# A two-layer transformer block on eight cores: everything behind the first attention put into one program over chunks of 512 tokens

## Chip, cores and metric

The kernel runs on the 8 cores of one Trainium2 chip. Each core works on one sequence of the batch of eight (2048 tokens of width 1024), and no core talks to another. The metric is the device time of the slowest core in microseconds; lower is better.

## The reference, cut to what is computed

Two pre-norm layers follow each other on the residual `x` of a sequence.

```python
x = x + L0_attn(layernorm(x))    # 16 heads of 64, softmax over all 2048 keys, Wqkv, Wo
x = x + L0_ffn(layernorm(x))     # 1024 -> 4096 -> 1024, exact gelu, weights made ternary
x = x + L1_attn(layernorm(x))    # 16 heads, q and k of 16 features, v of 64
x = x + L1_ffn(layernorm(x))     # silu(x Wg) * (x Wu), 1024 -> 3072 -> 1024, int weights / 127
```

The second attention has no softmax. With the feature map f(x) = [1, x / d^(1/4), vec(x x^T) / (sqrt(2) sqrt(d))], d = 16, its weights are the products f(q)·f(k), kept where the key is not later than the query, and each row is divided by its sum:

```python
A = jnp.tril(jnp.einsum('bhnf,bhmf->bhnm', qf, kf))
y = jnp.einsum('bhnm,bhme->bhne', A, v)
z = 1.0 / (jnp.einsum('bhlf,bhlf->bhl', qf, jnp.cumsum(kf, axis=2)) + EPS)
out = (y * z[..., None]) ... @ Wo
```

For one query and one key f(q)·f(k) = 1 + s/4 + (s/4)^2/2 with s = q·k. Up to a factor, which the division takes out, that is (s + 4)^2 + 16.

## The kernel before, in words

The residual lies transposed, features on partitions. A dense product of one chunk of 512 tokens and 128 output features is a **group**: 8 matmuls of 128x512 (one per 128 input features) into one PSUM bank, then one eviction. All weights are bf16 on chip; a DMA issued by POOL (GpSimd) converts float32 or int32 on the way.

- **Start** (L250 to L431): the first LayerNorm and the projections of the first pair of heads.
- **First attention** (`attn_pe`, `attn_act`, `attn_dve`, `attn_pool`, `attn_sp`, L501 to L845): 32 blocks b (8 pairs of heads by 4 chunks of queries), each of 16 steps. A step is two score matmuls (L510), one exp over 128x1024 on ACT (L642) and two value matmuls (L527); between them PE runs `fill`, the projections of the next pair. DVE (VectorE) takes a block's output out (`take_out`, L682), and SP passes its denominators through DRAM and back as reciprocals (den, DT, rden, RB; L814 to L835), after which `normalize` (L692, L693) writes `Y`. Meanwhile DVE makes `w1` and `w2` ternary in 128 slabs that POOL loads three ahead (L788) and stores as bf16 in DRAM (L806).
- **End of that program** (L626, L773): the product with `Wo`; SP reloads the residual `x`, 8 MB, into the resident tile `X` (L818).
- Then one program (a `Block`, with all engines meeting at its end) after another: `ln_phase` (L854: statistics by matmuls with a matrix of 1/1024, then apply), the first feed-forward (L1032, L1046) in two halves of 1024 tokens, `ln_phase`, the projections of the second attention (L1147, L1159, L1170), **the second attention as a recurrence** (`lin_pe`, `lin_act`, `lin_dve`, L1262 to L1440), `proj_phase` (L958), `ln_phase`, the second feed-forward (L1495, L1501, L1515), and one DMA of `X` to the output (L1592).

The recurrence takes 256 tokens of one head as a unit; there are 128 units, two heads in turn. A unit builds the 273 features of its keys and queries on DVE (L1394, L1409), transposes them on PE (L1272), multiplies scores inside the chunk (L1293, L1295), updates a state (L1300), reads the state (L1320 to L1324) and divides by the sum with Ln and Exp on ACT (L1362, L1364) and a broadcast by PE (L1280). Every step of a unit waits for another engine.

Of the kernel before, what the change touches and what calls it, by code (L numbers as in the profile page):

```python
# [17 lines left out]
D = 1024  # L18
# [18 lines left out]
def _col_chunk(a, ncols):  # L37
    k, m = a.shape
    t = a.reshape(k // 128, 128, m // ncols, ncols).transpose(2, 0, 1, 3)
    return np.ascontiguousarray(t)  # L40


def host_prepare(inputs):
# [24 lines left out]
    H["wd1"] = _col_chunk(np.asarray(inputs["L1_ffn_w_down"], np.int32).T, 128)
# [12 lines left out]
def build_program(T=2048):  # L81
    NT = T // 512
    NTT = T // 128
    NCH = T // 256
    TCH = T // 2
    NTCH = 2
    NCOL = TCH // 512
    NKT = T // 128
    NFB0 = FF // 512
    NFB1 = HID1 // 512  # L90
# [20 lines left out]
    dram["out"] = nc.dram_tensor("out", [128, NFC * T], F32, kind="ExternalOutput").ap()
    dram["w1b"] = nc.dram_tensor("w1b", [NFC, 128, FF], BF16, kind="Internal").ap()
    dram["w2b"] = nc.dram_tensor("w2b", [NK0, 128, D], BF16, kind="Internal").ap()
# [19 lines left out]
    IDN = sbuf("IDN", [128, 128], BF16)  # L133
# [18 lines left out]
    X = sbuf("X", [128, NFC * T], F32)  # L152


    place = [nc.sbuf_base - 4 * NFC * T]
# [11 lines left out]
    assert place[0] == nc.sbuf_base  # L167
    o_y = place[0]
    Y = at("Y0", NFC * T, BF16)
# [16 lines left out]
    XB = [at(f"XB{i}", NFC * 512, BF16, o_y + i * 2 * NFC * 512) for i in range(NT)]  # L186
    XSQ = [at(f"XSQ{i}", NFC * 512, BF16, o_w + i * 2 * NFC * 512) for i in range(2)]
# [5 lines left out]

    def xs(c, tc):
        return X[:, c * T + tc * 512: c * T + tc * 512 + 512]

# [245 lines left out]
    d_xr = [sem(f"d_xr{i}") for i in range(NT)]  # L442
# [11 lines left out]
    o_mm = sem("o_mm")  # L454
    o_ev = sem("o_ev")
# [31 lines left out]
    with ExitStack() as ps:  # L487
# [3 lines left out]
        w1q = dram["w1"].rearrange("c p (q f) -> c q p f", f=1024)  # L491
        w1bq = dram["w1b"].rearrange("c p (q f) -> c q p f", f=1024)

        def slab(w, s):
            return w1q[s // 4, s % 4] if w == 0 else dram["w2"][s]

        def slab_b(w, s):
            return w1bq[s // 4, s % 4] if w == 0 else dram["w2b"][s]


        def attn_pe(e):  # L501
# [30 lines left out]
            def fill(b):  # L532
# [4 lines left out]
                for j, (kind, a) in enumerate(FILL[b]):  # L537
# [47 lines left out]
                    else:  # L585
                        e.wait_ge(d_wo0, 16)
# [1030 lines left out]
```

## Time and profile before

| | |
|---|---|
| median of 3 runs | 2946.01 us (2942.69 to 2946.5) |
| span of the profiled execution, slowest core (core 7) | 2935.8 us |
| spans of the eight cores | 2905.1 to 2935.8 us |
| PE busy | 2337.9 us (80%) |
| ACT busy | 1223.2 us (42%) |
| DVE busy | 1114.3 us (38%) |
| mean granted TensorE clock, core 7 | 0.833 |
| instructions | 35309 |

The profiled execution has a span, from its first to its last instruction, and no device time of its own; the median of the runs is 10.2 us above that span. PE is TensorE, and "busy" counts a matmul from its start to its modelled end, so that overlapping matmuls look longer than the pitch at which they follow each other. The granted clock is a share of 2.4 GHz; 0.50 is 1.2 GHz.

### The profile page before, as it was taken

The numbers are of one execution on the slowest core, as the hardware profiler recorded it, in microseconds if no ns is written. First come the engines' busy times: TensorE is split into PE (matmuls) and PEld (weight loads), VectorE is DVE, ScalarE is ACT, GpSimd is POOL, SyncE is SP. The second block draws the span as 40 slices with busy tenths as digits, with TensorE's granted clock in tenths as the row PEclk, the third lists the DMA queues.
The fourth block names the chain that finished last, engine by engine and source line by source line (L and its number), as shares of the span: only waits on it lengthen the run. The fifth ranks groups of instructions, "written<-read, shape, count | busy, mean of one in ns | idle before, by whom it ended". The sixth has DMA issues, their size and how long they took to land. (4 is left out here: it accounts for less than half of the span.)

```text
span 2935.8 us, 35309 instructions; the slowest of 8 cores (2905.1 to 2935.8 us)
## 1 busy us (share of the span) xinstructions
PE 2337.9 (80%) x11156; PEld 1001.6 (34%) x11156; DVE 1114.3 (38%) x2056; ACT 1223.2 (42%) x1734; POOL 166.4 (6%) x271
## 2 busy tenths in 40 slices
PE   4888887878883769999985976666666849999996
PEld 1222222222221324444432633334333314444442
DVE  3444445445553330000022255555555343413420
ACT  1467655667782133113122145565555431111110
POOL 1010111111111000000000000000000000010000
PEclk8899988889887889999997965555555879999998
DMA  8133434534346032332212010000000045575527
GB/s 101 51 105 98 133 101 140 123 105 125 113 142 211 10 72 86 72 72 72 54 33 43 1 30 1 1 1 1 1 1 1 1 63 74 87 83 61 87 22 157
DMA packets 209425, 200.90 MB, mean 68 GB/s; under 512 B 130592, under 2 KB 177696, under 8 KB 208736
## 3 DMA queue, kind: packets, MB, share of 16 engines
q0 software_dynamic: 107328, 139.48, 23.4%
q1 hardware_dynamic: 101920, 59.16, 7.9%
q8 instruction: 99, 1.62, 0.2%
q14 instruction: 78, 0.64, 0.1%
HBM read 228.76 MB, written 25.43 MB: 87 GB/s over the span
## 5 line engine op out<-in xcount | busy, mean ns | idle before, releaser
L642 ACT ACTIVATE P<-S,NEGC 128x1024 bf16<-128x1024 f32 x512 | 551.4, 1122 | 234.7 <-PE S L510 208.3
L527 PE MATMUL G<-P,V 128*128 128x512 bf16 x1024 | 334.5, 411 | 5.8 <-DVE TU L682 4.8
L510 PE MATMUL S<-QP,KP 64*128 64x512 bf16 x1024 | 214.7, 414 | 35.4 <-ACT P L642 27.0
L1032 PE MATMUL PH<-XLNA,W1S 128*128 128x512 bf16 x1024 | 223.5, 382 | 15.2 <-DMA W1S<-w1b 14.1
L1046 PE MATMUL PH<-HSB,W2S 128*128 128x512 bf16 x1024 | 221.3, 379 | 2.1 <-ACT HSB L1057 2.1
L1495 PE MATMUL PGU<-XLN,WGS 128*128 128x512 bf16 x768 | 183.1, 382 | 26.4 <-DMA WUS<-wu 26.4
L1280 PE MATMUL PZB<-Z,ONES_B 1*64 1x256 bf16 x128 | 49.6, 387 | 174.8 <-DVE Y L1419 174.8
L1076 DVE TENSOR_TENSOR X<-X,TF 128x512 f32<-128x512 f32 x32 | 22.1, 692 | 434.1 <-ACT TF L1066 434.1
L1501 PE MATMUL PGU<-XLN,WUS 128*128 128x512 bf16 x768 | 182.7, 381 | 0.0
L1528 ACT ACTIVATE SGT<-PGU 128x512 bf16<-128x512 f32 x96 | 57.3, 597 | 269.7 <-PE PGU L1495 269.7
L1515 PE MATMUL PDN<-HH,WDS 128*128 128x512 bf16 x768 | 166.2, 379 | 2.9 <-DVE HH L1548 2.3
L1032 PEld LDWEIGHTS PH<-XLNA,W1S 128*128 128x128 bf16 x1024 | 100.6, 98 | 138.1 <-issue 19.0
L1356 ACT ACTIVATE QFM<-PTR 128x768 bf16<-128x768 bf16 x112 | 90.7, 810 | 135.4 <-PE PTR L1272 135.4
L510 PEld LDWEIGHTS S<-QP,KP 64*128 64x128 bf16 x1024 | 53.5, 94 | 270.0 <-issue 269.5
L1057 ACT ACTIVATE HSB<-PH,B 128x512 bf16<-128x512 f32 x128 | 87.9, 687 | 132.5 <-PE PH L1032 132.4
L1046 PEld LDWEIGHTS PH<-HSB,W2S 128*128 128x128 bf16 x1024 | 100.0, 98 | 123.4 <-issue 3.0
L1545 DVE TENSOR_TENSOR TT<-SGT,PGU 128x512 bf16<-128x512 bf16 x96 | 66.0, 687 | 189.7 <-ACT SGT L1528 189.7
L1419 DVE TENSOR_TENSOR Y<-YT,PZB 64x256 bf16<-64x256 bf16 x128 | 53.0, 414 | 171.9 <-ACT YT L1335 171.3
L1495 PEld LDWEIGHTS PGU<-XLN,WGS 128*128 128x128 bf16 x768 | 75.4, 98 | 118.2 <-issue 28.6
L1515 PEld LDWEIGHTS PDN<-HH,WDS 128*128 128x128 bf16 x768 | 74.9, 98 | 94.2 <-issue 4.3
L1501 PEld LDWEIGHTS PGU<-XLN,WUS 128*128 128x128 bf16 x768 | 75.5, 98 | 91.9 <-issue 2.2
L1066 ACT ACTIVATE TF<-PH,B 128x512 f32<-128x512 f32 x32 | 22.0, 687 | 201.5 <-PE PH L1046 201.5
(208 smaller groups left out, 3263.3 us busy)
## 6 DMA issues: line engine op xcount, KB each, us to landing
WSL<-w POOLq DMA_DIRECT2D x128, 512.0 KB, 4.7
W1S<-w1b SPq DMA_DIRECT2D x16, 1024.0 KB, 5.2
W2S<-w2b SPq DMA_DIRECT2D x16, 1024.0 KB, 6.6
WGS<-wg POOLq DMA_DIRECT2D x12, 1024.0 KB, 9.6
WUS<-wu POOLq DMA_DIRECT2D x12, 1024.0 KB, 13.9
WDS<-wd POOLq DMA_DIRECT2D x16, 768.0 KB, 8.2
RB<-rden SPq DMA_DIRECT2D x64, 128.0 KB, 4.3
w1b<-WTB POOLq DMA_DIRECT2D x32, 256.0 KB, 4.0
```

The costliest lines, as they stand in the source:

```text
L510: m = e.matmul(S[:, (i % 2) * 1024 + aa * 512: (i % 2) * 1024 + aa * 512 + 512], KP[pr % 2][64 * aa:64 * aa + 64, kt * 128:(kt + 1) * 128] ...
L527: m = e.matmul(G[b % 2][:, aa * 512:(aa + 1) * 512], V0[:, v0:v0 + 128], P[i % 4][:, aa * 512:(aa + 1) * 512], start=(kt == 0), stop=(kt = ...
L642: e.activation(P[i % 4][:, :], S[:, (i % 2) * 1024:(i % 2) * 1024 + 1024], AF.Exp, bias=NEGC[pr % 2][:, 0:1]).then_inc(s_exp, 1)
L1032: i = e.matmul(PH1[:, (g % 4) * 512:(g % 4) * 512 + 512], W1S[fb % 2][:, c * 512 + fi * 128: c * 512 + fi * 128 + 128], XLN[:, x0: x0 + 51 ...
L1046: i = e.matmul(PH1[:, (g % 2) * 512:(g % 2) * 512 + 512], W2S[dcc % 2][:, k * 128:(k + 1) * 128], HSB[:, k * TCH + col * 512: k * TCH + co ...
L1057: e.activation(HSB[:, fidx * TCH + col * 512: fidx * TCH + col * 512 + 512], PH1[:, (g % 4) * 512:(g % 4) * 512 + 512], AF.Gelu, bias=B1[: ...
L1356: e.activation(QFM[j % 3].rearrange("p (c t f) -> p t c f", c=3, t=2), PTR.rearrange("p (t c f) -> p t c f", t=2, c=3), AF.Copy).then_inc( ...
L1495: i = e.matmul(PGU[:, (g % 2) * 512:(g % 2) * 512 + 512], WGS[fb % 2][:, c * 512 + fi * 128: c * 512 + fi * 128 + 128], XLN3[:, c * T + x0 ...
L1501: i = e.matmul(PGU[:, 1024 + (g % 2) * 512: 1024 + (g % 2) * 512 + 512], WUS[fb % 2][:, c * 512 + fi * 128: c * 512 + fi * 128 + 128], XLN ...
L1515: i = e.matmul(PDN[:, (n % 2) * 512:(n % 2) * 512 + 512], WDS[dcc % 2][:, k * 128:(k + 1) * 128], HH[:, k * TCH + col * 512: k * TCH + col ...
L1528: e.activation(SGT[:, :], PGU[:, (g % 2) * 512:(g % 2) * 512 + 512], AF.Sigmoid, scale=Q127).then_inc(g_sig, 1)
L1545: e.tensor_mul(TT1[:, :], SGT[:, :], PGU[:, (g % 2) * 512:(g % 2) * 512 + 512])
```

## The change

The start and the 512 steps of the first attention stay. Three things change there: its product with `Wo` and the reload of `x` leave the program; POOL gets 27 more DMAs (`cast_weights`), one in each of the first 27 blocks, each of which copies 128x4096 (or 128x3072) weights from DRAM to DRAM and makes them bf16; and `X` is no longer resident.

Everything behind it is one program, the **tail**. `order_of_work` writes one list of tokens, `SEQ`, and each engine walks that list and does its part of each token:

- a unit of dense work is 8 matmuls of 128x512 (`eight`), tokens W0, F0a, F0b, QK, V, W1, G, U, F1b, by chunk of 512 tokens;
- the second attention is direct: S is one step of scores (up to two key tiles of 128 by 512 queries into 1024 columns of PSUM), ACT squares it (L1263), DVE adds 16 and masks the diagonal, P multiplies with the values two units later. There are 320 steps: 192 full ones of two times 512 columns, and for each of 64 heads and chunks one of 512+384 and one of 256+128. They are spread between the dense units at rates of 0.45 to 1.2 steps per unit;
- a pair of heads ends with its denominators through DRAM, as in the first attention, here on POOL's queue (DN, DL, DS, RB) with RC and NM on DVE; 32 pairs;
- the residual lives in DRAM. Each of the 128 pieces of 128x512 is loaded (XL), added to by DVE and stored (XS) through a ring of 6 tiles; POOL issues both. The last stage stores to the output;
- the 12 LayerNorms of one chunk each are tokens C (copy and square of a piece on ACT), ST (16 matmuls), LE (Ln and Exp on ACT), AP (apply on DVE);
- SP does nothing but load 172 slabs of weights, 128 rows of 8 KB (6 KB for F1b), into a ring of 5.

PSUM: two banks for the dense units, two pairs for scores, two for outputs.

```diff
+            def cast_weights(k):
+                if k < 7:
+                    e.dma_start(dram["wsb"][k], dram["wsf"][k]).then_inc(d_pc, 16)
...
+                if n % 4 == 1:
+                    cast_weights(n // 4)
...
-            for g in range(NFC * NT):
-                tc, fc = divmod(g, NFC)
...
-                    m = e.matmul(S[:, (g % 4) * 512:(g % 4) * 512 + 512],
-                                 WO0[:, c * 1024 + fc * 128: c * 1024 + fc * 128 + 128],
...
-                            X.rearrange("p (c t) -> p c t", c=NFC)[:, :, tc * 512:(tc + 1) * 512],
-                            dram["x"].rearrange("p (c t) -> p c t", c=NFC)[
...
+        for kind, c in (("W0", 0), ("W0", 1), ("W0", 2), ("F0a", 0), ("F0b", 0), ("F0a", 1),
+                        ("F0b", 1), ("QKV", 0)):
+            stage(kind, c)
+        attention(0, 0.45)
+        for kind, c in (("F0a", 2), ("W0", 3), ("QKV", 1), ("F0b", 2)):
+            stage(kind, c)
+        attention(1, 0.85)
+        stage("F0a", 3, (8, "W1", 0))
+        stage("QKV", 2)
+        stage("F0b", 3)
+        attention(2, 1.1)
+        stage("F1a", 0, (8, "W1", 1))
+        stage("QKV", 3)
+        stage("F1b", 0)
+        attention(3, 1.2)
+        stage("F1a", 1, (16, "W1", 2))
+        for kind, c in (("F1b", 1), ("F1a", 2), ("W1", 3), ("F1b", 2), ("F1a", 3), ("F1b", 3)):
+            stage(kind, c)
...
+                    for kt, q0, nq, col in segs:
+                        i = e.matmul(PS[u % 2][:, col:col + nq],
+                                     KF[:, (h // 8) * T + kt * 128: (h // 8) * T + kt * 128 + 128],
+                                     QM[w % NQM][:, q0:q0 + nq], start=True, stop=True)
...
+                    e.activation(AB[u % NAB][:, 0:size], PS[u % 2][:, 0:size], AF.Square,
+                                 bias=CB[:, 1:2]).then_inc(a_q, 1)
...
+                    i = e.tensor_scalar_add(a[:, 0:size], a[:, 0:size], 16.0)
...
+                    if m >= NXP:
+                        e.wait_ge(d_xs[m % NXP], 16 * (m // NXP))
...
+                    e.dma_start(XP[m % NXP][:, :], src).then_inc(d_xl[m % NXP], 16)
...
+            for n, src in enumerate(SLAB_SRC):
+                if n >= NWR:
+                    e.wait_ge(mm, SLAB_END[n - NWR])
+                e.dma_start(WR[n % NWR][:, 0:src.shape[-1]], src).then_inc(d_wr[n % NWR], 16)
```

How PE's order moves, in the second attention. Before, one unit of the recurrence (PG scores, PST state, PZB broadcast, PTR transposes, PY outputs); nothing else is on PE until the last unit is done:

```order
L1293 MATMUL PG<-RHQ,KF 128x256 [waits u_bld,u_sev,u_sq]
L1295 MATMUL PG<-RHQ,KF 128x128
L1300 MATMUL PST<-V,KFB_1 128x65 x6
L1280 MATMUL PZB<-Z_1,ONES_B 64x256 [waits u_z,u_out]
L1272 MATMUL PTR<-IDN,QFTK 128x128 [waits u_qft,u_qfm]
L1272 MATMUL PTR<-IDN,QFTK 128x128 x5
L1314 MATMUL PY<-ASB,V 65x256 [waits u_a,u_out]
```

Now, in a stretch of the feed-forward (PD is a dense unit, PS the scores, PY the outputs of the second attention):

```order
L1180 MATMUL PS<-QM_8047,KF 128x512 [waits a_q]
L1180 MATMUL PS<-QM_8047,KF 128x512
L1103 MATMUL PD<-XLN_8024,WR_8044 128x512 [waits ev1,d_wr3]
L1103 MATMUL PD<-XLN_8024,WR_8044 128x512 x7
L1196 MATMUL PY<-AB_8050,V_8039 65x512 [waits a_e,a_m]
L1196 MATMUL PY<-AB_8050,V_8039 65x512
L1180 MATMUL PS<-QM_8047,KF 128x512 [waits a_q]
L1180 MATMUL PS<-QM_8047,KF 128x384
L1103 MATMUL PD<-XLN_8024,WR_8044 128x512 [waits ev0,d_wr3]
L1103 MATMUL PD<-XLN_8024,WR_8044 128x512 x7
```

Between two steps of attention there is now a dense unit that waits for its own bank and its slab alone.

How ACT's order moves, at a LayerNorm. Before, the LayerNorm is a program of its own, and the gelus have another:

```order
L901 ACTIVATE lnMB_1<-lnPM_1 128x512 [waits y_st,y_app]
L902 ACTIVATE lnU_1<-lnPM_1 128x512
L904 ACTIVATE lnW_1<-lnW_1,CB 128x512 [waits y_w]
L906 ACTIVATE lnR_1<-lnW_1 128x512
L936 UNCONDITIONAL_BRANCH
L1106 UNCONDITIONAL_BRANCH [waits barrier_Pool_Activation_PE_DVE_SP_release]
L1057 ACTIVATE HSB<-PH,B 128x512 [waits f_mm] x64
```

Now it stands among the gelus (HB) of the chunk before it in the list:

```order
L1241 ACTIVATE SQ<-XP_8031 128x512
L1208 ACTIVATE HB<-PD,B 128x512 [waits mm] x2
L1247 ACTIVATE MEAN<-PD 128x512 [waits mm,l_ap2]
L1248 ACTIVATE MSQ<-PD 128x512
L1208 ACTIVATE HB<-PD,B 128x512 [waits mm]
L1253 ACTIVATE VAR<-VAR,CB 128x512 [waits ev0]
L1255 ACTIVATE RSTD<-VAR 128x512
L1208 ACTIVATE HB<-PD,B 128x512 [waits mm] x28
```

The gelu behind RSTD is the eviction that frees a bank for PE, and it now stands behind Ln and Exp.

How the residual's DMAs move. Before, SP reloads all of `X` in four DMAs, between the last denominators' store and their load (den, DT and rden are the denominators on their way):

```order
L814 DMA den<-TU 1x512 [waits po_ev]
L815 DMA den<-TU 1x512
L818 DMA X<-x 128x8x512 x4
L825 DMA DT<-den 128x8 [waits d_dn,s_rc]
L828 DMA rden<-DT 128x8 [waits s_rc]
```

Now POOL loads and stores single pieces (XP is a tile of the ring, xr the residual in DRAM), a load behind the store of the same tile:

```order
L1381 DMA xr<-XP_8033 128x512 [waits ev1]
L1374 DMA XP_8031<-x 128x512 [waits d_xs1,x_c]
L1381 DMA xr<-XP_8034 128x512 [waits ev0]
L1374 DMA XP_8032<-x 128x512 [waits d_xs2,x_c]
L1381 DMA xr<-XP_8035 128x512 [waits ev1]
L1374 DMA XP_8033<-x 128x512 [waits d_xs3,x_c]
```

The reload no longer stands ahead of the denominators, and each load now waits for a store.

## Rows read from the trace of the kernel before

**Rows 1.** Windows by stage, core 7: stretch, length, busy per engine, clock, DMA share, GB/s.

```profile
core 7: us, PE busy (x) PEld busy (x) DVE busy (x) ACT busy (x) POOL busy (x), PEclk, DMA share, GB/s
115.00:906.00 791.00, 657.54 (x2774) 185.38 (x2774) 383.89 (x463) 554.61 (x527) 109.36 (x205) 0.90 0.42 122
922.00:966.00 44.00, 0.00 (x0) 0.00 (x0) 2.02 (x5) 0.00 (x0) 0.00 (x0) 0.50 0.68 197
1019.00:1070.00 51.00, 19.46 (x64) 7.26 (x64) 29.66 (x17) 25.16 (x21) 0.00 (x0) 0.72 0.08 23
1070.00:1520.00 450.00, 444.84 (x2048) 200.65 (x2048) 21.83 (x32) 111.20 (x161) 0.00 (x0) 0.99 0.31 73
1520.00:1588.00 68.00, 19.94 (x64) 7.43 (x64) 30.20 (x18) 25.16 (x21) 1.62 (x3) 0.67 0.27 46
1705.00:2283.00 578.00, 379.50 (x2416) 226.23 (x2416) 331.60 (x1125) 339.77 (x737) 0.03 (x1) 0.50 0.02 5
2343.00:2407.00 64.00, 20.53 (x64) 7.56 (x64) 29.62 (x16) 24.77 (x21) 6.35 (x6) 0.67 0.28 37
2407.00:2912.00 505.00, 500.87 (x2304) 225.84 (x2304) 153.70 (x224) 77.70 (x129) 37.22 (x34) 0.99 0.56 71
2912.00:2936.00 24.00, 0.00 (x0) 0.00 (x0) 0.48 (x1) 0.00 (x0) 0.00 (x0) 0.56 0.89 350
```

**Rows 2.** Chain that ended last: start us, length us, what.

```profile
2389.52 17.48 DMA WUS<-wu
2413.70 1.73 PE PGU L1495 x8
```

**Rows 3.** Groups by line, ACT: busy us, mean ns | idle before, releasers.

```profile
L642 ACT ACTIVATE P<-S,NEGC 128x1024 bf16<-128x1024 f32 x512 | 551.4, 1122 | 234.7 <-PE S L510 208.3 <-DVE NEGC L763 26.1
L1057 ACT ACTIVATE HSB<-PH,B 128x512 bf16<-128x512 f32 x128 | 87.9, 687 | 132.5 <-PE PH L1032 132.4
L904 ACT ACTIVATE lnW<-lnW,CB 128x512 f32<-128x512 f32 x12 | 8.7, 722 | 20.5 <-DVE lnW L927 20.5
L906 ACT ACTIVATE lnR<-lnW 128x512 bf16<-128x512 f32 x12 | 7.6, 630 | 0.8
L902 ACT ACTIVATE lnU<-lnPM 128x512 f32<-128x512 f32 x12 | 7.1, 590 | 0.0
L1057 ACT ACT_TABLE_LOAD x1 | 1.3, 1283 | 13.4 <-PE PH L1032 13.4
```

**Rows 4.** Groups by line, DVE.

```profile
L671 DVE TENSOR_SCALAR TMP<-WSL,THRV 128x1024 bf16<-128x1024 f32 x64 | 48.3, 755 | 9.2 <-DMA WSL<-w 4.5 <-issue 4.4
L773 DVE SCALAR_TENSOR_TENSOR X<-S,BO,X 128x512 f32<-128x512 f32 x32 | 23.8, 750 | 29.7 <-PE S L626 29.4 <-issue 0.2
L931 DVE TENSOR_TENSOR XLN<-XLN,lnR 128x4096 bf16<-128x4096 bf16 x8 | 18.3, 2292 | 1.2 <-issue 0.2
```

**Rows 5.** Waits in the first attention (115 to 906): total us, times, longest.

```profile
DVE Y L692 <- DMA RB<-rden: 44.3, 15, 5.7
PE G L551 <- DVE TU L682: 36.6, 13, 5.4
```

**Rows 6.** Timeline, end of the first attention: start us, length, instruction [idle before].

```profile
906.13 1.23 DVE L682 COPY TU<-G 128x1024 f32<-128x1024 f32 x1 [0.16 <-issue]
919.53 0.68 DVE L692 TENSOR_TENSOR Y<-TU,RB 64x512 bf16<-64x512 f32 x1 [2.08 <-DMA RB<-rden]
921.08 1.22 DVE L682 COPY TU<-G 128x1024 f32<-128x1024 f32 x1 [0.16 <-issue]
923.04 20.61 SPq L818 DMA_DIRECT2D X<-x  x4
```

**Rows 7.** DMA issues: KB each, median us from issue to landing.

```profile
W1S<-w1b SPq DMA_DIRECT2D x16, 1024.0 KB, 5.2
WUS<-wu POOLq DMA_DIRECT2D x12, 1024.0 KB, 13.9
w1b<-WTB POOLq DMA_DIRECT2D x32, 256.0 KB, 4.0
```

More of the change, by code:

```diff
@@ L151, in build_program @@
     THRV = sbuf("THRV", [128, 2], F32)
-    X = sbuf("X", [128, NFC * T], F32)
-    place = [nc.sbuf_base - 4 * NFC * T]
+    o_base = -(-nc.sbuf_base // 32) * 32
+    place = [o_base]
     def at(name, cols, dt, off=None):
@@ L441, in build_program @@
     d_wo0 = sem("d_wo0")
-    d_xr = [sem(f"d_xr{i}") for i in range(NT)]
+    d_pc = sem("d_pc")
     s_s = sem("s_s")
@@ new lines, in build_program @@
+    NXP, NWR, NAB, NYU, NQM = 6, 5, 4, 4, 3
+    HEADS = 16 * NT
+    place[0] = o_base
+    XLN = [at(f"XLN{i}", NFC * 512, BF16) for i in range(3)]
+    SQ = at("SQ", NFC * 512, BF16)
+    MEAN = at("MEAN", 512, BF16)
+    RSTD = at("RSTD", 512, BF16)
+    MSQ = at("MSQ", 512, F32)
+    VAR = at("VAR", 512, F32)
+    XP = [at(f"XP{i}", 512, F32) for i in range(NXP)]
+    QC = [at(f"QC{i}", 1024, BF16) for i in range(2)]
+    KF = at("KF", 2 * T, BF16)
+    assert place[0] <= o_y
+    place[0] = o_y
@@ new lines, in build_program @@
+    V1 = at("V1", NTT * 1040, BF16)
+    HB = at("HB", 32 * 512, BF16)
+    WR = [at(f"WR{i}", 4096, BF16) for i in range(NWR)]
+    Y1 = at("Y1", NFC * 512, BF16)
+    QM = [at(f"QM{i}", 512, BF16) for i in range(NQM)]
+    AB = [at(f"AB{i}", 1024, BF16) for i in range(NAB)]
+    YU = [at(f"YU{i}", 512, F32) for i in range(NYU)]
+    RB1 = at("RB1", 1024, F32)
+    DT1 = [at(f"DT1{i}", 8, F32) for i in range(2)]
+    SG = [at(f"SG{i}", 512, BF16) for i in range(2)]
+    assert place[0] <= nc.sbuf_usable_end, place[0]
@@ new lines, in build_program, with steps_of @@
+    v1 = V1.rearrange("p (t h f) -> p t h f", t=NTT, h=16)
+    def steps_of(t):
+        full = [[(2 * i, 0, 512, 0), (2 * i + 1, 0, 512, 512)] for i in range(2 * t)]
+        return full + [[(4 * t, 0, 512, 0), (4 * t + 1, 128, 384, 512)],
+                       [(4 * t + 2, 256, 256, 0), (4 * t + 3, 384, 128, 256)]]
+    STEPS = [(16 * t + h, s, i == len(steps_of(t)) - 1)
+             for t in range(NT) for h in range(16) for i, s in enumerate(steps_of(t))]
+    FIRST = [next(u for u, s in enumerate(STEPS) if s[0] == w) for w in range(HEADS)]
@@ new lines, in build_program @@
+    M_OF = {m: key for key, m in PIECE.items()}
+    LN_OF = {}
+    for tok in SEQ:
+        if tok[0] == "C":
+            LN_OF[M_OF[tok[3]][:2]] = tok[1]
+    USER = {}
+    for (kind, c), n in LN_OF.items():
+        last = {"F0b": ("V", c, 1, 3), "W1": ("U", c, 23), "W0": ("F0a", c, 31)}[kind]
+        USER[n] = GROUP[last] + 1
+    LN_FOR = {("F0a", c): LN_OF["W0", c] for c in range(NT)}
+    LN_FOR |= {("QKV", c): LN_OF["F0b", c] for c in range(NT)}
+    LN_FOR |= {("F1a", c): LN_OF["W1", c] for c in range(NT)}
@@ new lines, in build_program @@
+    AFTER = {"W0": 0, "F0b": 1, "W1": 2}
+    BEFORE = {"F0b": "W0", "W1": "F0b", "F1b": "W1"}
+    d_wr = [sem(f"d_wr{i}") for i in range(NWR)]
+    d_xl = [sem(f"d_xl{i}") for i in range(NXP)]
+    d_xs = [sem(f"d_xs{i}") for i in range(NXP)]
+    d_dn1 = sem("d_dn1")
+    d_dt1 = sem("d_dt1")
+    d_rs1 = sem("d_rs1")
+    d_rb1 = sem("d_rb1")
+    mm = sem("mm")
+    ev = [sem("ev0"), sem("ev1")]
+    x_c = sem("x_c")
+    l_un = sem("l_un")
+    l_rs = sem("l_rs")
+    l_ap = sem("l_ap2")
```

1270 lines of the change are left out of this document (519 added, 751 removed).

## The prediction

> **What bounds the kernel now.** I read the windows by stage first, then the chain of waits, the groups by line, the waits of the first attention, and the timeline of its end.
>
> The windows [rows 1] show two kinds of stage. In the feed-forwards PE is busy for 445 of 450 us and 501 of 505 us at a clock of 0.99, so there PE itself is the limit. Behind the first attention the other stages leave PE waiting: the recurrence takes 578 us with PE busy for 380 of them, all at a clock of 0.50, which is the 1.2 GHz level; the three LayerNorm programs take 51, 68 and 64 us for 64 matmuls each; 44 us pass without a matmul while `X` is reloaded; and 24 us store the output. These come to 829 us of the 2030 us between the last value matmul of the first attention (906) and the end. In the chain of waits [rows 2] the reader is to see the price of a dense unit: 8 matmuls in 1.73 us, so 0.216 us each at 2.4 GHz. The groups of ACT and DVE [rows 3, 4] give durations for the new work. The timeline [rows 6] shows what happens at 906: DVE is a block behind, and one pass of denominators, from copying an output to multiplying it, takes 13.4 us (906.13 to 919.53).
>
> The sum is made in the profiled execution: its span is 2935.8 us, the median of the runs is 10.2 us above, and I add those 10.2 at the end.
>
> **What the change removes.** The recurrence, the LayerNorm programs, the reload, the output store and the meetings of engines between programs all go. So does every instruction of the old stages, and I cost the whole stretch behind 906 anew.
>
> **PE's work in the tail.** Dense matmuls of 128x512: W0 256, F0a 1024, F0b 1024, QK 128, V 256, W1 256, G and U 1536, F1b 768, statistics 12 x 16 = 192; together 5440 x 0.216 = 1175 us. Attention: 192 full steps x 4 matmuls x 0.216 = 166 us; 64 pairs of diagonal steps with 2 x 1280 columns, 2.5 matmuls' worth each way, 64 x 5 x 0.216 = 69 us. Together **1410 us** if PE never waits and has its full clock. The attention is therefore not hidden: it is 235 us of PE in the place of 578.
>
> **The other engines have room.** ACT by its rows [rows 3]: gelu 128 x 0.687 = 88; silu 96 and QK 16, at 0.59 each, 66; token C 96 x 2 x 0.59 = 113; squares 192 x 1.122, 64 of 896 columns at about 1.0 and 64 of 384 at about 0.6, 318; LayerNorm 12 x (2 x 0.59 + 0.722 + 0.630) = 30; table loads 24 x 1.283 = 31. That is 646 us. DVE [rows 4]: 128 additions, 32 V copies and 96 U products at up to 0.75, 192; 12 applies as two passes of 2.29, 55; 320 additions of 16 at no more than 0.755, 242; masks, queries, outputs and normalising about 160. That is 650 us. Neither reaches half of 1410, and the evictions run beside PE's next unit in the other bank. If that cover went, PE would wait for each eviction.
>
> **Edge at the front.** The last output is copied at 921.08 [rows 6]. The reload that now sits between its denominators' store and load is gone, so the pass should take about 14.8 us, as from the one at 906.13 to the end of its two products: tail at 936. First slab in 5.2 us [rows 7]: first matmul at **941**. The start of the product with Wo, which used to run at 906, is lost with it.
>
> **Casts beside the first attention.** 27 copies of 1 MB or less, one per block of 791/32 = 24.7 us. POOL issues a cast ahead of the slab three later; that slab is wanted some three quarters of a block later, 18.5 us. A 1 MB converting load landed in 13.9 us [rows 7], at worst 17.5 [rows 2], so slabs should be in time. But the small DMAs of the denominators share the 16 DMA engines, busy at 0.42 [rows 1]; DVE already waits for them in 15 blocks, 3.0 us each, and PE waits 36.6 us for DVE's copies [rows 5]. Below: 0. Above: 3.0 us in each of 27 blocks, 81. Most of a wait is hidden by the three steps before a block's fill, so I take **12**.
>
> **LayerNorm among gelus.** Ln and Exp need another table than gelu or silu. From the end of a unit ACT does its gelu 0.687, table 1.283, Ln 0.722, Exp 0.630, table 1.283 and the next gelu 0.687: 5.3 us. PE meets that bank again 3.46 us (two units) on, so it waits 1.8, with handovers 2.5: 12 x 2.5 = **30**. Bounds: 0 where no gelu follows, and 12 x 5.3 = 63. The rows show a load alone, 1283 ns, at the start of a program, where there is nothing to drain. By the Trainium skill ("ScalarE: Activation LUTs", What ACT_TABLE_LOAD costs) each switch also drains for about 1.38 us: by that the wait would be 4.6 us and the sum 25 us higher, which no run here has shown.
>
> **The residual through DRAM.** In the W stages a piece comes every 1.73 us and brings 262 KB in, 262 KB out and a quarter of a slab. The reload moved 197 GB/s at a DMA share of 0.68, so 290 GB/s at full share; the first feed-forward's weights 73 at 0.31, so 235; the output 350 at 0.89, so 393 [rows 1]. A unit then needs between 2.0 us (all at 393) and 1.81 + 1.11 = 2.9 us. W0 of chunks 0 to 2 stand in a row, 24 units and two statistics, 48.4 us of PE: between 0 and 22 us short, I take **15**. The other five W stages have 14 to 21 us of PE for 8 units, against 23: 0 to 26 us, and the rings are full when they begin, so **15**. In F0b and F1b a piece comes only every 6.9 or 5.2 us, which hides a load and a store of 4.0 each [rows 7]; without that cover each piece would cost its 4.0.
>
> **Denominators in the tail.** A pass takes 13.4 us and is given nine units, 15.6 us at least and over 20 where steps stand between. What queues behind a late one is serious: RC and NM stand in DVE's order, ahead of evictions. **10** (bounds 0 and 96, below).
>
> **The rest.** PE's gaps let the clock fall for a while: **15** (0 to 142, below). The 128 diagonal matmuls of 128 columns are priced by their columns, 0.054 each; at a full pitch each they would cost 21 more, so between 0 and 21: **8**. The last addition and a store of 4.0 [rows 7]: **5**, in place of 24.
>
> Sum: 941 + 12 + 1410 + 30 + 15 + 15 + 10 + 15 + 8 + 5 = 2461 us of span, + 10 = **2471 us**.
>
> **Rivals.**
>
> *The clock stays below full.* In the first attention, with waits between steps, it is 0.90, and 0.50 in the recurrence [rows 1]. For it: the tail has the same kind of steps. Against: between two steps stands a unit that waits only for its bank, and the stages made of such units have 0.99. At 0.90 the 1410 us grow by 157 in place of 15: **2613**.
>
> *DVE waits for denominators.* POOL's queue is strictly in order, and a den DMA can stand behind an XL that waits for a 4.0 us store. If each of 32 pairs costs the 3.0 us that such waits cost now and PE feels it all, 96 in place of 10: **2557**. For it: DVE waits there in 15 of 32 blocks today [rows 5]. Against: nine units of slack. The Trainium skill ("SBUF — State Buffer", SBUF: two separate sides) says that DMAs from POOL cannot have their descriptors written while DVE runs in a mode that uses two ports. At up to 0.755 us for each of a pair's five DMAs a pass would take 17.2 us, more than the nine units at their shortest. No row separates it; it speaks for this rival.
>
> *Casts slow the first attention* by the upper bound, 81 in place of 12: **2540**.
>
> *Slower than before: casts block POOL's queue.* Slabs come behind the casts. A cast that takes longer than 18.5 us holds up the next block's ternary pieces, and with them DVE's evictions and PE. Break-even lies at (2946 - 2471)/27 = 17.6 us more, so at a cast of 36 us. At 45 us: 2471 - 12 + 27 x 26.5 = **3174**. For it: no row shows DRAM to DRAM. Against: 36 us is twice the worst converting load of that size [rows 2].
>
> That the change doesn't do what it says is excluded by the order of PE, which shows dense units between the steps.
>
> **How the numbers follow.** My forecast 0.65 (its own range 2395 to 2535), the clock 0.10, denominators 0.13, casts 0.08, slower 0.04. The range 2395 to 2600 holds the forecast's case, denominators and casts, and leaves out the clock's and the slow case. Below 2395 nearly every wait would have to vanish (941 + 1410 + 5 + 10 = 2366). A measurement here tells apart about 0.2%, 6 us; faster by more 0.95, within it 0.01, slower by more 0.04.
>
> **What would show it.** Right: first tail matmul near 941 + 12, a tail of some 1500 us with PE's units 1.73 us apart and a clock of 0.97 or more; PE idle before units mostly for ACT at LE and for DVE in W0. Wrong: first attention over 860 us (casts); DVE idle for RB or DT more than 60 us (denominators); DVE idle for XP in F0b (residual); clock at 0.90.

## The result and the profile after

| | before | after |
|---|---|---|
| median of the runs | 2946.26 us | 2635.84 us (2622.02 to 2731.25) |
| ratio of the runs | | 0.8941, 95% interval 0.8903 to 0.898 |
| profiled execution, time | | 2643.88 us |
| its span, slowest core | 2935.8 us (core 7) | 2642.3 us (core 2) |

The kernel is faster, by 310 us; 2471 was forecast, and the time is outside the range, 36 us above its upper end. In the tables of this section and the next, a median can hold a disturbed run; the ratios leave such runs out, and where the two differ the ratio is what counts.

The windows of core 2 after the change, with the columns of [rows 1]: the first attention, the first three W stages, and the rest of the tail in four stretches.

```profile
core 2: us, PE busy (x) PEld busy (x) DVE busy (x) ACT busy (x) POOL busy (x), PEclk, DMA share, GB/s
115.00:1076.00 961.00, 682.04 (x2781) 187.96 (x2780) 385.02 (x466) 556.39 (x529) 125.55 (x232) 0.82 0.55 127
1112.00:1194.00 82.00, 57.60 (x224) 22.58 (x222) 27.20 (x39) 30.42 (x53) 22.09 (x41) 0.89 0.78 260
1200.00:1500.00 300.00, 292.25 (x1356) 132.37 (x1355) 45.90 (x81) 99.36 (x148) 21.03 (x39) 0.99 0.50 171
1500.00:1600.00 100.00, 87.23 (x391) 38.75 (x390) 41.66 (x92) 36.84 (x56) 21.46 (x40) 0.91 0.49 160
1600.00:2400.00 800.00, 770.23 (x3687) 362.56 (x3685) 339.81 (x748) 416.51 (x501) 129.46 (x238) 0.99 0.44 145
2400.00:2642.00 242.00, 226.83 (x1052) 102.50 (x1050) 50.89 (x79) 38.17 (x61) 25.27 (x47) 0.98 0.50 172
```

The tail is what it was meant to be: PE is busy almost throughout, at a clock of 0.98 to 0.99 outside two short stretches. The first row is the surprise. Nearly the same number of matmuls (2781 against 2774) took 791 us before [rows 1] and takes 961 now, at a clock of 0.82 in place of 0.90. In the profiled executions the change gained 464 us behind the first attention (2030 before, 1566 now) and gave back 170 inside it, where the only new work is 27 DMAs with one semaphore; the ternary slabs and some tiles also lie elsewhere in memory.

The waits in that stretch, 115 to 1110 us, that answer to [rows 5]: total us, times, longest. TU is the tile into which DVE copies a block's output, and G the PSUM tile that the copy frees.

```profile
DVE Y L674 <- DMA RB<-rden: 205.8, 29, 13.9
PE G L549 <- DVE TU L664: 140.0, 13, 15.3
PE G L566 <- DVE TU L664: 28.0, 7, 8.7
PE G L525 <- DVE TU L664: 4.0, 1, 4.0
DVE TMP L653 <- DMA WSL<-w: 2.8, 4, 0.8
```

DVE's wait for the broadcast reciprocals was 44.3 us in 15 blocks and is 205.8 in 29, so 7.1 us at a time in 29 of 32 blocks. PE's waits for the copies queued behind it (TU) grew from 47.1 us (36.6 [rows 5], and two smaller ones) to 172.0. A table of PE's other waits adds 18.1 us (27.0 to 45.1) for exponentials, and its busy time grew by 24.5 us, since nearly the same matmuls ran at a lower clock. 124.9 + 18.1 + 24.5 is 167.5 of the 170 us. The weight slabs are not late: DVE waits 2.8 us for them in all.

The DMA issues, with the columns of [rows 7]:

```profile
WSL<-w POOLq DMA_DIRECT2D x128, 512.0 KB, 6.9
RB<-rden SPq DMA_DIRECT2D x64, 128.0 KB, 6.3
wsb<-wsf POOLq DMA_DIRECT2D x7, 1024.0 KB, 9.2
wgb<-wg POOLq DMA_DIRECT2D x6, 1024.0 KB, 10.9
wub<-wu POOLq DMA_DIRECT2D x6, 1024.0 KB, 10.6
wdb<-wd POOLq DMA_DIRECT2D x8, 768.0 KB, 8.4
DT<-den SPq DMA_DIRECT2D x32, 4.0 KB, 1.7
rden<-DT SPq DMA_DIRECT2D x32, 4.0 KB, 6.3
```

A cast lands in 8.4 to 10.9 us (medians of the four groups), which is quick. But the 4 KB store of the reciprocals took 1.4 us before, and 6.3 now; the 128 KB broadcast 4.3, and 6.3 now. The reading of the denominators (DT) is as it was, 1.7.

One block shows how. Timeline of the changed kernel, 920 to 946 us, all engines, most rows left out: start us, length, instruction [idle before].

```profile
920.92 0.86 POOL L766 DMA_DIRECT2D wdb<-wd  x1
...
923.22 0.20 DVE L668 RECIPROCAL DT<-DT 128x8 f32<-128x8 f32 x1 [0.19 <-issue]
923.50 0.34 SPq L808 DMA_DIRECT2D rden<-DT  x1
...
932.49 0.45 SPq L813 DMA_DIRECT2D RB<-rden  x1
932.99 0.72 SPq L815 DMA_DIRECT2D RB<-rden  x1
942.40 0.68 DVE L674 TENSOR_TENSOR Y<-TU,RB 64x512 bf16<-64x512 f32 x1 [11.83 <-DMA RB<-rden]
943.10 0.69 DVE L675 TENSOR_TENSOR Y<-TU,RB 64x512 bf16<-64x512 f32 x1
943.94 1.23 DVE L664 COPY TU<-G 128x1024 f32<-128x1024 f32 x1 [0.16 <-issue]
...
945.32 0.59 PE L549 MATMUL G<-XLN,WQP 128*128 128x512 bf16 x1 [15.32 <-DVE TU L664]
```

The cast leaves POOL 2.6 us ahead of the reciprocals' store (2.1 to 6.5 us in 26 of the 27 blocks with a cast). SP holds the broadcast until that store has landed, 8.9 us later. By then the cast has landed too (9.3 us after its issue, at 930.2); the broadcast shares the engines with two slabs and two stores of POOL and takes 8.5 us. In every 2 us from 922 to 940 the DMA share is 0.92 or more, so I read these waits as waits for the engines; no run separates them from waits for memory. DVE stands still for 11.83 us, copies the output last of all, and PE, which needs that tile of PSUM for its fill pieces, has waited 15.32. The clock follows: it is 1.00 from 930 to 932, just behind the last matmul, 0.50 (1.2 GHz) from 934 to 948, and 1.00 again from 950. The same pair of value matmuls is busy 0.60 us at 929.39 and 1.04 us at 946.38.

The tail, PE's waits from 1106 us to the end (its largest rows, and one smaller):

```profile
PE PD L1103 <- DMA WR<-wsb: 36.5, 1, 36.5
PE PD L1103 <- DVE XP L1280: 23.2, 12, 8.9
PE PS L1180 <- DVE QM L1323: 13.6, 3, 10.9
PE PY L1196 <- DVE AB L1336: 10.9, 10, 3.5
PE PD L1103 <- ACT HB L1208: 7.0, 6, 2.3
PE PD L1103 <- ACT MSQ L1248: 5.0, 2, 2.5
PE PD L1166 <- DVE XP L1280: 3.0, 2, 2.6
```

The first row is the edge, which ends with the first tail matmul at 1111.88. The rest, with the rows left out, come to 78.8 us. From 1111.88 to 2642.3 the tail took 1530 us; the prediction's terms for it make 1508 (1410 + 30 + 15 + 15 + 10 + 15 + 8 + 5).

### The profile page after: what moved, and what is told of

Read it like the earlier page. It is cut to its first block, busy times and chain, and to the rows that moved or that the text cites. A ratio compares the mean times of both kernels' runs of the same rounds, so it can differ in the third digit from the quotient of the medians.

```text
span 2642.3 us, 32105 instructions; the slowest of 8 cores (2566.9 to 2642.3 us)
## 1 busy us (share of the span) xinstructions
PE 2184.8 (83%) x9764; PEld 875.0 (33%) x9764; DVE 956.7 (36%) x1564; ACT 1201.6 (45%) x1385; POOL 362.1 (14%) x670
## 4 chain that ended last, share of the span: by engine, by line
PE 44%; DMA 8%; issue 2%; DVE 2%; ACT 1%; DVEq 1%; POOL 0%; ACTq 0%; POOLq 0%; SPq 0%
PE PD L1103 22%; PE PD L1156 11%; PE PY L1196 4%; PE PS L1180 4%; DMA xr<-XP 2%; DMA RB<-rden 2%; DMA rden<-DT 2%; PE PD L1166 1%; PE PD L1131 1%; DMA den<-YU 1%; DMA DT<-den 1%; DMA XP<-x 1%; DVEq L1312 0%; DVE XLN L1314 0%; DVEq L1333 0%
## 5 line engine op out<-in xcount | busy, mean ns | idle before, releaser
L1103 PE MATMUL PD<-XLN,WR 128*128 128x512 bf16 x2688 | 616.3, 381 | 16.5 <-ACT HB L1208 7.0
L1263 ACT ACTIVATE AB<-PS,CB 128x1024 bf16<-128x1024 f32 (+1 forms) x320 | 311.6, 985 | 314.1 <-PE PS L1180 313.7
L1156 PE MATMUL PD<-HB,WR 128*128 128x512 bf16 x1792 | 403.5, 380 | 1.3 <-DVE XP L1284 1.3
L1103 PEld LDWEIGHTS PD<-XLN,WR 128*128 128x128 bf16 x2688 | 261.0, 98 | 330.0 <-issue 30.5
L508 PE MATMUL S<-QP,KP 64*128 64x512 bf16 x1024 | 220.7, 426 | 52.9 <-ACT P L624 45.1
L1331 DVE TENSOR_SCALAR AB<-AB 128x1024 bf16<-128x1024 bf16 (+1 forms) x320 | 123.7, 387 | 376.9 <-ACT AB L1263 375.8
L1156 PEld LDWEIGHTS PD<-HB,WR 128*128 128x128 bf16 x1792 | 174.8, 98 | 208.5 <-issue 4.8
L1180 PE MATMUL PS<-QM,KF 128*128 128x512 bf16 (+3 forms) x640 | 166.3, 349 | 14.4 <-DVE QM L1323 13.6
L1196 PE MATMUL PY<-AB,V 128*65 128x512 bf16 (+3 forms) x640 | 164.9, 348 | 14.8 <-DVE AB L1336 10.9
L1103 PE MATMUL PD<-Y,WR 128*128 128x512 bf16 x512 | 124.5, 396 | 58.1 <-DMA WR<-wsb 36.5
L1240 ACT ACTIVATE XLN<-XP 128x512 bf16<-128x512 f32 x96 | 60.1, 626 | 185.9 <-DVE XP L1282 114.9
L1208 ACT ACTIVATE HB<-PD,B 128x512 bf16<-128x512 f32 x128 | 87.5, 687 | 115.3 <-PE PD L1103 115.2
```

The costliest lines, as they stand in the source:

```text
L508: m = e.matmul(S[:, (i % 2) * 1024 + aa * 512: (i % 2) * 1024 + aa * 512 + 512], KP[pr % 2][64 * aa:64 * aa + 64, kt * 128:(kt + 1) * 128] ...
L1103: i = e.matmul(PD[g % 2][:, :], W[:, c * 512 + fi * 128: c * 512 + fi * 128 + 128], xln[:, c * 512: c * 512 + 512], start=(c == 0), stop=( ...
L1156: i = e.matmul(PD[g % 2][:, :], W[:, k * 128:(k + 1) * 128], HB[:, k * 512: k * 512 + 512], start=(k == 0), stop=(k == nk - 1))
L1180: i = e.matmul(PS[u % 2][:, col:col + nq], KF[:, (h // 8) * T + kt * 128: (h // 8) * T + kt * 128 + 128], QM[w % NQM][:, q0:q0 + nq], star ...
L1196: i = e.matmul(PY[w % 2][:, q0:q0 + nq], V1[:, kt * 1040 + h * 65: kt * 1040 + h * 65 + 65], AB[u % NAB][:, col:col + nq], start=(FIRST[w] ...
L1208: e.activation(HB[:, f * 512: f * 512 + 512], PD[g % 2][:, :], AF.Gelu, bias=B1[:, f:f + 1]).then_inc(ev[g % 2], 1)
```

## The experiments

Theory, after the result: the casts cost what they cost because a cast is under way on the DMA engines, or has just held up what stands there, when the small transfers of the denominators need them, and DVE's order turns that lateness into PE's. Rivals: the new layout of the first attention or of memory makes it slow; casts cost by their bytes at any moment; the tail hides further errors. DVE's waits for RB and DT below are of each run's first attention. For the denominators each block has one chain: outputs copied, their last row stored (den), read as 128x8 (DT), inverted on DVE behind a chosen slab of the ternary work, stored (rden), broadcast (RB), multiplied.

| run | median us | ratio to before (95%) | RB wait | DT wait |
|---|---|---|---|---|
| after | 2635.84 | 0.8941 (0.8903 to 0.898) | 205.8 | 3.3 |
| e1_casts_alone | 3138.38 | 1.0515 (1.0484 to 1.0545) | 197.5 | none |
| e2_no_casts | 2477.64 | 0.8408 (0.8376 to 0.8441) | 60.1 | 7.1 |
| e3_cast_late | 2533.66 | 0.859 (0.8569 to 0.861) | 90.6 | 18.6 |
| e4_cast_quarters | 2562.24 | 0.8698 (0.8651 to 0.8745) | 116.0 | 14.8 |
| e5_late_early_recip | 2505.43 | 0.8533 (0.8516 to 0.8549) | 26.0 | 69.2 |
| e6_early_recip | 2504.77 | 0.8521 (0.8501 to 0.8542) | 72.9 | 19.9 |
| e7_cast_first | 2527.34 | 0.8595 (0.8552 to 0.8638) | 80.0 | 34.8 |
| e8_cast_first_early | 2617.81 | 0.858 (0.8531 to 0.8629) | 25.7 | 137.4 |
| e9_early_ring7 | 2632.02 | 0.8497 (0.8461 to 0.8534) | not compared | not compared |
| e10_no_casts_early | 2443.52 | 0.832 (0.8295 to 0.8344) | 14.4 | 15.0 |
| e11_cast_second_early | 2490.24 | 0.8493 (0.847 to 0.8515) | 52.2 | 27.4 |

### The casts alone, in the kernel before

```diff
+    dram["spare"] = nc.dram_tensor("spare", [27, 128, 4096], BF16, kind="Internal").ap()
...
+                if n % 4 == 1 and n // 4 < 27:
+                    e.dma_start(dram["spare"][n // 4], dram["w1"][n // 4 % 8]).then_inc(d_pc, 16)
...
+            e.wait_ge(d_pc, 16 * 27)
```

> The kernel before with 27 copies of the same size added to POOL's queue at the places where the change has its casts (float32 to bf16, DRAM to DRAM, result unused), and nothing else of the change. Theory: the casts' traffic holds up the small DMAs of the denominators (rden, RB), DVE waits for them at the end of a block, and that wait goes through to the end: 2946 + 160 = about 3105 us, DVE's wait for RB near 205 us. Rival (the slabs' new layout and the new DRAM tensors slow the first attention, not the casts): 2946 us, DVE's wait near 44 us.

It is slower by 5.15%, 152 us, with nothing else changed but that all 27 casts are of 1 MB, where the change has eight of 768 KB. Its waits and its DMA issues:

```profile
DVE Y L694 <- DMA RB<-rden: 197.5, 29, 14.9
PE G L553 <- DVE TU L684: 137.2, 13, 14.9
```

```profile
RB<-rden SPq DMA_DIRECT2D x64, 128.0 KB, 4.9
rden<-DT SPq DMA_DIRECT2D x32, 4.0 KB, 9.6
spare<-w POOLq DMA_DIRECT2D x27, 1024.0 KB, 12.8
```

The first attention ends at 1070.3 us here, at 1075.0 in the change and at 906.3 in the kernel before: the casts by themselves make nearly the whole loss. For the layout some 7 us are left, since the next run, without casts, ends it at 913.2.

### The change without its casts

```diff
-                if n % 4 == 1:
-                    cast_weights(n // 4)
...
+                if kind not in ("F0a", "F0b"):
+                    j = len(SLAB_SRC) % 8
+                    src = dram["w2b"][j][:, 0:src.shape[-1]]
...
-            e.wait_ge(d_pc, 16 * 27)
```

> The changed kernel without its casts: the tail reads ternary slabs in the place of all other weights, so the same bytes move in the tail. It leaves out the conversion and computes with wrong weights. Theory: the first attention is back at 906 us, first tail matmul near 942, and the whole takes 2636 - 165 = about 2470 us. Rival (layout): 2636 us.

2477.64 us, where the prediction without its 12 us for casts is 2459. So in the changed kernel the casts cost 5.3% of before (0.8941 - 0.8408), 157 us, and the rest of the prediction's sum holds within 19 us.

### The cast two slabs later

```diff
-                if n % 4 == 1:
+                if n % 4 == 3:
```

> Each cast is issued two slabs later in its block, behind the third ternary piece instead of the first; same casts, same bytes. Theory (the cast lies ahead of rden and RB): those two are through before it starts, DVE's wait for RB falls below 90 us, 2500 to 2540 us. Rival (bytes: the traffic as such slows the attention, whenever it runs): 2636 us as before.

The same 27 casts with the same bytes cost 54 us (0.859 - 0.8408, of 2946) in place of 157. The reciprocals' store lands in 1.7 us again. That the 157 us are paid for the bytes at whatever moment is refuted; most of them hang on when the casts are under way. DVE's wait for RB, 90.6 us, just misses the forecast of under 90. How much of the 54 is paid for bytes this run does not tell.

### Each cast in four quarters

```diff
+                    c = src.shape[-1] // 4
+                    e.dma_start(dst[:, q * c:(q + 1) * c], src[:, q * c:(q + 1) * c]).then_inc(d_pc, 16)
...
-                if n % 4 == 1:
-                    cast_weights(n // 4)
+                cast_weights(n // 4, n % 4)
```

> Each cast is cut into four of a quarter of the columns, one ahead of each of the four slabs of its block; same bytes, spread over the block. Theory (small DMAs wait for what is queued ahead of them): they wait for at most a quarter, about 2.5 us, 27 x 2.5 = 68 us above no casts, 2540 us. Rival (bytes): 2636 us as before.

Between the two: 2562.24 us, RB 116.0 us, the store of the reciprocals in 3.3 us. The first theory's 2540 is missed by 22 us. It fits that quarters are issued in every part of a block, so that some always meet the chain, at a lower price each. The profile's part 3, the row of POOL's queue, of the change without casts, with them, and with quarters (packets, MB, share of the engines' time):

```profile
q0 software_dynamic: 59664, 172.40, 24.3%
```

```profile
q0 software_dynamic: 60960, 198.62, 29.0%
```

```profile
q0 software_dynamic: 75216, 198.62, 31.3%
```

27 casts are 1296 packets for 26.2 MB written, some 20 KB each; 108 quarters are 15552 packets, 1.7 KB each. The Trainium skill ("DMA: Bandwidth & Descriptors", Queues, rings and completion order) says that each engine takes the queues that have work in turn, a whole packet at a time. The rows agree in direction, since the small store waits 6.3 us beside large packets and 3.3 beside small ones; no run shows a single packet's turn.

### The reciprocals one slab earlier

Two versions, the cast late and the cast where the change has it, both with:

```diff
-                    if j == 1 and b > 0:
+                    if j == 0 and b > 0:
                         reciprocals(b - 1)
```

> The cast stands behind the block's third slab (as in the run before of that place, 2533.7 us) and the reciprocals of the denominators behind the block's first slab instead of its second, so that the reciprocals' store leaves SP some 7 us sooner and the broadcasts can land before the cast is issued. Theory (the 4 KB and 128 KB transfers of the denominators lose their time while a cast is under way on the same 16 DMA engines): DVE's wait for RB falls from 90.6 us to 60 or less, what it is without any casts, and the time to 2480 to 2505 us. Rival (casts cost the first attention by their bytes, at whatever moment): it stays at 2534 us.

> The changed kernel with only the reciprocals moved, behind the block's first slab; the casts stay behind the first slab too. In a block read from the changed kernel's trace the cast was issued at 920.9 us and the reciprocals' store at 923.5, so the store now leaves about when the cast does or just ahead of it, and the broadcasts about 922, and have until the normalization at 934 or so. Theory (collision): the store lands in 2 to 3 us in place of 6.3, the broadcasts in 6 to 9, DVE waits for RB 60 to 110 us in place of 205.8, and the time is 2490 to 2550 us. Rival (it is the casts' bytes): 2636 us. If the reciprocals come too soon, DVE waits for DT in RB's place, 20 us or more, and little is won.

In e6 one digit of the changed kernel differs, on an engine that issues no cast, and 4.2% of before's time (0.8941 - 0.8521), 124 us, come back. A block of it, same columns as above:

```profile
782.18 0.20 DVE L668 RECIPROCAL DT<-DT 128x8 f32<-128x8 f32 x1 [0.19 <-issue]
782.45 0.34 SPq L808 DMA_DIRECT2D rden<-DT  x1
783.65 0.53 POOL L766 DMA_DIRECT2D wdb<-wd  x1
784.01 0.45 SPq L813 DMA_DIRECT2D RB<-rden  x1
...
797.30 0.68 DVE L674 TENSOR_TENSOR Y<-TU,RB 64x512 bf16<-64x512 f32 x1 [0.19 <-issue]
```

Now the store leaves 1.2 us ahead of the cast (ahead by 0.2 to 1.3 us in 23 of the 27 blocks) and has landed 1.6 us later, at 784.01. The broadcasts meet the cast (their median over the run is 9.0 us, the longest of any version here), but in this block they have 13 us until DVE wants them, and DVE waits for nothing. In e5 the broadcasts are free (RB 26.0), and the late cast runs into the next block's reading instead (DT 69.2): 2505, where the theory said at most 2505 and an RB wait of at most 60.

### The cast ahead of the first slab

```diff
-                if n % 4 == 1:
+                if n % 4 == 0:
```

> The changed kernel with each cast issued behind the fourth slab of the block before (ahead of the first slab of its own block) in place of the first. At a landing time of 9 to 13 us it is under way while the stationary denominators are stored and read, which have two slabs of DVE's work to spare, and over when the reciprocals' store leaves. Theory: DVE waits for RB 60 to 90 us, for DT up to 30, and the time is 2485 to 2530 us. Rival (bytes): 2636 us. If the broadcasts of the block before are still to land when the cast is issued, RB's wait stays over 120 us and the time over 2560.

> Both edits: the cast ahead of the block's first slab and the reciprocals behind that slab. Now the denominators' reading falls under the cast and has one slab to spare in place of two. Theory: DVE's wait moves to DT (over 30 us, against 24 or less where the reciprocals stand behind the second slab), RB's falls, and the time is 2490 to 2560 us, no better than the cast first alone. Rival (bytes): 2636 us.

e8 has the early reciprocals too. The wait moves as foreseen, from RB to DT: with the cast first DT costs 34.8 us (up to 30 were forecast, a miss), and 137.4 where the reciprocals have one slab less to spare. By the ratios the two are equal. e8 has 163 us of waits and is still 106 us faster than the change with 209. That a wait for DT always costs less does not follow: against e10 (below), e8 has 134 us more of waits for 77 us of time, but e5, whose waits are mostly for DT as well, has 66 for 63. Why e8 gets off cheaper stays open.

### A seventh room in the tail's ring

```diff
-    NXP, NWR, NAB, NYU, NQM = 6, 5, 4, 4, 3
+    NXP, NWR, NAB, NYU, NQM = 7, 5, 4, 4, 3
```

> The version with the reciprocals behind the first slab (2504.8 us), and seven rooms instead of six in the ring of residual pieces of the tail. In the changed kernel the three W0 stages in a row took 82 us, and TensorE waited there 21.0 us for DVE's additions, which waited 26.6 us for pieces of x to arrive: a room turns around in a store of 5.4 us, a load of 5.7 and an addition, and six pieces of 1.7 to 1.9 us do not cover that. Theory: a seventh room covers it; TensorE's wait for the additions falls from 14.6 us (in that version) to 5 or less, and the time to 2490 to 2500 us. Rival: the transfers are held up by the weight slabs that share the engines, and a seventh piece under way only makes each slower: 2502 to 2508 us.

A miss. PE's wait for the additions in the first W stages is the same: 14.5 to 17.3 us on cores 4 to 7 of e6, 13.7 to 17.1 on those of this run. The pieces land as before (x in 5.8 us). The ratio, 0.8497, is not apart from 0.8521. The DMA share there is 0.78, against 0.44 to 0.50 in the other stretches of the tail in the table above; that the transfers themselves are the limit fits this, and no run takes them away. The share by itself does not make PE wait: from 2450 to 2500 us it is 0.84, and PE is busy for 48.7 of the 50.

### The floor, and the best version

> The version without casts (its tail reads slabs of w2 in place of all weights not made ready, so it computes something else), and with the reciprocals behind the first slab. It gives the floor that the versions with casts are to be held against. Without the move it took 2477.6 us, with DVE waiting 60.1 us for RB and TensorE 39.6 for TU. Theory: the wait for RB falls to under 15 us, as 26.0 us did where the cast stood late; DVE waits for DT in part of it; the time is 2440 to 2470 us, so 35 to 65 us of the casts' cost are still in the version with early reciprocals. Rival: the chain is bound elsewhere (TensorE's fill pieces), and the time stays at 2470 to 2480 us: then the casts cost 25 to 35 us there.

> The reciprocals behind the first slab, and the cast behind the second. With the reciprocals early, the cast behind the first slab gave 2504.8 us (DVE waited 72.9 us for RB and 19.9 for DT) and behind the third 2505.4 (26.0 and 69.2: the cast, 12 us long, then runs into the next block's reading of the denominators); without casts it is 2443.5 (14.4 and 15.0). Theory (DVE loses what the cast's time overlaps with the denominators' transfers): between the two the overlap at either end is smaller, the two waits come to 50 to 80 us together in place of 93 to 95, and the time to 2475 to 2500 us. Rival (what is left, some 60 us, is paid for the casts' bytes at any place): 2500 to 2510 us again.

Without casts the early reciprocals give 2443.52 us, 26 less than late ones by the ratios (34 by the medians): the chain was already late before the change, by the 44.3 us of [rows 5]. With the casts behind the second slab they give 2490.24 (its edit: `n % 4 == 2` in place of 1, and the early reciprocals). The two waits of the best version:

```profile
DVE Y L674 <- DMA RB<-rden: 52.2, 8, 14.0
DVE DT L668 <- DMA DT<-den: 27.4, 12, 6.0
```

79.6 us, where 50 to 80 were expected, and 29.4 without casts: 50 us more of waits, and 1.7% of before (0.8493 - 0.832), 51 us, of time. The two sizes agree, so a price of the bytes beside these waits need not be assumed. This version beats both kernels, by 15.1% the one before and by 5% the change. Its RB waits are now 8, but up to 14.0 us long: in some blocks the two still meet.

Behind the first attention the versions hardly differ. From the last value matmul to the end of the span the change takes 1567 us, and the other changed versions 1560 to 1575 (e9 left out): what the casts cost, they cost inside the first attention.

## Why the prediction was wrong

**The step that failed is "Casts beside the first attention".** It took 12 us, with 81 as its upper bound, and the measured price is 157. The mechanism was named: small DMAs of the denominators share the DMA engines with the casts. Its size went wrong in two ways.

- The bound was no bound. "Above: 3.0 us in each of 27 blocks" took the mean of the waits before, where no cast is about, as the worst that a cast could do. A cast is under way for 8.4 to 10.9 us (12.8 in e1), and the chain passes the engines twice in a row, store and broadcast; in the block above both were late, the second behind what the cast had held up. The nearest row for the price of one meeting was in the text already, a converting load of that size landing in 13.9 us [rows 7]. The wait came to 7.1 us in 29 blocks, and up to 13.9.
- "Most of a wait is hidden by the three steps before a block's fill" has no row behind it. Of the 161 us by which DVE's wait grew, PE felt 125 directly as waits for TU. With more waits between the matmuls the clock of the stretch fell from 0.90 to 0.82, as in the block above, for another 24.5 us.

The question that was not asked is the order: what is issued just behind the cast? The cast stands behind the first slab's turn on POOL, the reciprocals behind the second slab on DVE, so a block issues up to a megabyte some 2 to 6.5 us ahead of the 4 KB on which DVE will wait. That can be read from the two programs; the prediction looked only at what queues behind the cast on POOL, the slabs, and there it was right (2.8 us).

**The other steps, each against its own number.**

- *Edge at the front*: from the last value matmul (1075.0 against 906.3) to the first of the tail 36.9 us, forecast 35. Right.
- *PE's work, clock and diagonal tiles*: 1410 + 15 + 8 = 1433 forecast. The tail without PE's 78.8 us of waits and the last 13 us is 1439. Right; the rival that the clock stays at 0.90 is out, with 0.98 to 0.99 in 1342 us.
- *Residual through DRAM*: 15 + 15 forecast. PE waited 21.0 us for additions in W0 of chunks 0 to 2 and 6.5 us for those elsewhere (23.2 + 3.0 + 1.3 less 21.0). Right in sum, less so in its parts. The prediction put it on the speed of the transfers; that a seventh room changes nothing (e9) fits, and is no proof.
- *LayerNorm among gelus*: 30 forecast, 7.5 for gelus and 5.0 for a statistics bank in W0. Right in size where the case occurs, wrong in how often. Two LayerNorms stand between gelus with nothing else beside them, and there PE waited 2.31 us each for the gelu behind the second load. Two more have steps of attention beside the gelus and cost 0.62 and 0.94. The other eight have no gelu or silu soon behind them, or stand among silus and steps of attention; PE's waits for a bank there were 0.6 us or less. The timeline at one of the first two; the 2.31 of its first line is ACT's own idle time, that of the last is PE's wait:

```profile
1207.05 0.69 ACT L1208 ACTIVATE HB<-PD,B 128x512 bf16<-128x512 f32 x1 [2.31 <-PE PD L1103]
1207.76 1.28 ACT L1253 ACT_TABLE_LOAD   x1
1209.05 0.72 ACT L1253 ACTIVATE VAR<-VAR,CB 128x512 f32<-128x512 f32 x1
1209.84 0.63 ACT L1255 ACTIVATE RSTD<-VAR 128x512 bf16<-128x512 f32 x1
1210.49 1.28 ACT L1208 ACT_TABLE_LOAD   x1
...
1212.72 2.71 PE L1103 MATMUL PD<-XLN,WR 128*128 128x512 bf16 x6 [2.31 <-ACT HB L1208]
```

  The loads stand 0.02 us behind the instruction before them. The drain of 1.38 us per switch, which the prediction cited from the Trainium skill ("ScalarE: Activation LUTs", What ACT_TABLE_LOAD costs) with 25 us for the sum (33 if the handovers are counted as in the 2.5), does not appear here: the trace disagrees, and the row's price stood.
- *Denominators in the tail*: 10 forecast, with the sign "DVE idle over 60 us would be wrong". DVE idled 61.9 us for RB and 24.5 for DT there, and that was a poor sign: PE's waits for DVE's queries, tiles, values and products come to some 36 us altogether, and of these I followed one to a late broadcast, of 10.9 us (DVE 12.69 us idle for RB at 1657.87). The others, some 25 us, had no term of their own. The rival's 96 us were not paid. The rule on POOL's descriptors that spoke for it (the Trainium skill, "SBUF — State Buffer", SBUF: two separate sides) stays open: stores of 4 KB landed in 3.1 us from POOL's queue in the tail, 1.4 from SP's before, and no run tells the rule from the traffic beside them.
- *End*: last addition to the end 12.8 us, forecast 5. An out store lands in 4.3 us at the median, and in 2.3 at the median of the last seven, so it is not all of it; what the rest is stays open.
- *The slower rival*, a cast of 36 us that blocks POOL, is out: a cast landed in 14.0 us at most, and the slabs were on time.
- The 10.2 us around the span were 1.6 in this execution.

So all other terms sum to within some 20 us (e2 gave 2478 for 2459), and 145 of the 165 us missed are one term's. That the others come so close is in part luck: LayerNorm was priced some 17 us too high, and DVE's waits some 26 us too low. The rival "casts slow the first attention" had the right place with a chance of 0.08 and a price of 81; at twice that price it was the case that came.

## What to carry to other kernels

A bulk transfer that is "off the critical path" still takes the DMA engines for as long as it lands, so ask at which moment it is issued and which small transfer of a dependent chain is issued next, on any queue; as the upper bound of a meeting take the bulk's own landing time, once for each link of the chain (here a cast lands in 8.4 to 10.9 us, two links follow, and the price came to 5.8 us of time per cast). Where the order of issue can be chosen, let the small store leave ahead of the bulk: here the shift of a 0.2 us instruction by one slab was worth 124 us. And a wait on an engine that works in strict order is not hidden because other engines have work; look at what stands next on that engine and who needs it.

## What the runs showed of the hardware

- Transfers from different queues hold each other up far beyond their sizes: a 4 KB store on SP's queue landed in 1.4 us without casts (in the kernel before, e2 and e10), in 6.3 us beside casts on POOL's, and in 9.6 us in e1; with the store 1.2 us ahead of the cast it was 1.4 again.
- The order counts for more than the bytes: the same 27 casts cost 157 us behind the first slab and 54 behind the third, and 51 behind the second with the early reciprocals.
- A cast from DRAM to DRAM, 1 MB written out of 2 MB read, lands in 9.2 to 10.9 us in the change, and in up to 15.8 (e7) where it is issued at another place of the block.
- DVE's waits for the chain pass nearly one to one into the time: from e10 to the change they grow by 180 us (29.4 to 209.1) and the time by 183 by the ratios (0.8941 - 0.832). The other versions with casts, e3 to e7 and e11, lie within some 10 us of this; e8 does not (134 us of waits for 77 of time).
- Waits cost PE twice: with more gaps the granted clock of the first attention fell from 0.90 to 0.82, and nearly the same matmuls were busy 24.5 us longer. Without casts and with early reciprocals (e10) it was 0.91, and they were busy 650.9 us in place of 682.0.
